# Attention over 64 keys: residual and bias as matmuls, the weighted values turned, a quotient over whole rows

## The chip, the cores and the metric

The kernel runs as one launch on the 8 cores of one Trainium2 chip. Each core runs the same program on its own order of the batches. The metric is device time in microseconds (us) of the slowest core, as the median of several executions. Each kernel also has one profiled execution, whose trace is read here on its slowest core (core 2). Engines: PE is TensorE (PEld are its weight loads), DVE is VectorE, ACT is ScalarE, POOL is GpSimd, SP is SyncE, which issues the DMAs.

## The reference

Two transformer blocks. The first cross-attention is what the change touches; the rest stays as it is.

```python
def _L0_xattn_ref(decoder_input, encoder_output, mask, Wq, bq, Wk, bk, Wv, bv, Wo, bo):
    B, S, D, H = (2, 512, 256, 16); K = D // H
    q = _split_heads(decoder_input @ Wq + bq)
    k = _split_heads(encoder_output @ Wk + bk)
    v = _split_heads(encoder_output @ Wv + bv)
    score = jnp.einsum('bhqd,bhkd->bhqk', q, k) / jnp.sqrt(jnp.float32(K))
    score = score * mask
    score = jnp.where(score == 0, jnp.float32(-1000000000.0), score)
    align = jax.nn.softmax(score, axis=-1)
    ctx = jnp.einsum('bhqk,bhkd->bhqd', align, v)
    return ctx.transpose(0, 2, 1, 3).reshape(decoder_input.shape[0], -1, D) @ Wo + bo

x = x + _L0_xattn_ref(_layernorm(x), ctx_1024, mask, Wq, ...)   # 16 batches, 512 rows, 64 keys, width 256
x = x + _L0_ffn_ref(_layernorm(x), ...)                         # a quantised FFN with maxima over all of x
x = x + _L1_xattn_ref(...)                                      # own batches alone from here
x = x + _L1_ffn_ref(...)                                        # routed experts
```

## The kernel before

Every core runs the first attention over all 16 batches, since the FFN behind it needs maxima over the whole of x; the stages behind (`ffn_in`, `tail`) are the same text before and after.

`first_attention` holds x in SBUF as 64 tiles of 128 rows by 256 (`g.res`) and goes through them in pairs, 32 units of 256 rows. Each engine's program is written out by hand as a loop over `n`. In iteration `n` an engine does a piece of several units at once, `live(n, LAG)` picks unit `n - LAG`: HT (1) turns the normalised rows, QP (2) makes the queries, SC (4) scores, mask and exponent, PT (5) turns the probabilities and weighs the values, OT (6) and OUT (7) the heads' output and its projection. One iteration is called a step below. The five engines meet only at semaphores; each runs its own list strictly in the order written.

High precision comes from splitting a number into two 16-bit parts, high and low, and taking three products (`PASSES`). ACT makes the high part by a copy, DVE the low part by a subtraction.

In a step of before, by line:

- PE: scores of the pair's two tiles (L379), the projection by Wo into bank 0 (L437), the turns of the two probability tiles (L391), the turn of the finished heads (L449), the weighing (L401), the turn of the normalised rows (L465), the queries (L477). There is one pair of banks for scores (`ps_s`), so the second tile's scores wait for the first tile's mask (`masked`).
- DVE: for each tile mask times scores (L627), the fill for masked places (L631), the row maximum (L638); for each tile the reciprocal of 16 row sums (L643) and the quotient (L647); for the pair the low parts of heads (L709), rows (L715) and queries (L720), the residual sum (L699), and the statistics of the new rows (L729).
- ACT: the exponent (L518), the copies of turned probabilities out of PSUM (L514), the normalised rows (L546), the high parts.
- POOL: adds the fill (L331), subtracts the maximum (L335), adds the projection's bias to x (L338).

In L401 the turned probabilities are the weights (128 by 128) and the values, with a column of ones for the row sum, stream past as 34 columns:

```python
last = nc.tensor.matmul(ps_v[:, 2 * pair:2 * pair + 2, :].rearrange("p h c -> p (h c)"),
                        probs_t[:, t, a], vbd[:, tile // TPB, pair], start=True, stop=True)
```

Before the first scores (n < 4) stand the loads, the statistics of the first tiles (L613), keys (L345, L596, L599), values (L366, stored by DVE at L606), and the keys spread over heads (`kbd`: high by ACT at L502, low by POOL at L317).

## Time and profile before

| | |
|---|---|
| median of 3 runs | 1006.6 us (1006.03 to 1006.96) |
| the profiled execution | 1007.27 us, span of its slowest core 1005.5 us |
| spans of the 8 cores | 996.6 to 1005.5 us |
| PE busy | 776.6 us, 77% of the span |
| DVE busy | 848.5 us, 84% |
| ACT busy | 544.3 us, 54% |
| POOL busy | 454.3 us, 45% |
| granted TensorE clock, mean of the core | 0.888 of full speed |

The span runs from the first to the last instruction of a core; the time has a little around it. A share of the span is a mean over stages that have different limits, so the first attention has to be read by itself. A busy PE is not a PE at its peak: its matmuls overlap, and their ends are modelled.

### The profile page before, as it was taken

To read this page: it belongs to the slowest core of one execution; us is meant where nothing else is said; L and a number is where in the kernel's file an instruction comes from. 1 tells how busy PE (TensorE), PEld (TensorE's weight loads), DVE (VectorE), ACT (ScalarE), POOL (GpSimd) and SP (SyncE) were. 2 spreads that over 40 slices of the span, in tenths; PEclk is the share of its full clock that TensorE was granted. 3 is DMA by queue.
4 is the path that set the end of the run, shared out by engine and by line. 5 is a ranking of instruction groups with operands and counts; after the bars stand their busy time and mean duration, and the time that the engine had idled before them with its cause. 6 is when DMAs were issued, how large, how long until landed. Compare 5 with 4: busy or idle time off the path is not lost. (4 is left out here: it accounts for less than half of the span.)

```text
span 1005.5 us, 16046 instructions; the slowest of 8 cores (996.6 to 1005.5 us)
## 1 busy us (share of the span) xinstructions
PE 776.6 (77%) x5848; PEld 558.5 (56%) x5848; DVE 848.5 (84%) x1480; ACT 544.3 (54%) x798; POOL 454.3 (45%) x287
## 2 busy tenths in 40 slices
PE   2657999999999999983466666645847696799995
PEld 0436888888888888872222222223416384456563
DVE  6887898999999999965999999993758774878886
ACT  5223565665566656531587888973834362334441
POOL 4034887888888888863899500001004102000000
PEclk8675788999999999977698999986978697999998
DMA  8600000000000000004222100000004100011101
GB/s 240 194 4 4 6 7 6 28 28 9 7 7 7 10 7 7 1 1 142 89 73 74 52 1 1 0 1 22 1 3 127 48 1 2 16 49 48 48 17 42
DMA packets 36791, 35.85 MB, mean 36 GB/s; under 512 B 12258, under 2 KB 33124, under 8 KB 36708
## 3 DMA queue, kind: packets, MB, share of 16 engines
q1 hardware_dynamic: 36516, 34.25, 11.2%
q8 instruction: 49, 0.80, 0.3%
q0 software_dynamic: 192, 0.52, 0.2%
q14 instruction: 34, 0.28, 0.1%
HBM read 24.28 MB, written 10.49 MB: 35 GB/s over the span
## 5 line engine op out<-in xcount | busy, mean ns | idle before, releaser
L331 POOL TENSOR_TENSOR first_probs<-first_probs,wide 128x1024 f32<-128x1024 f32 x64 | 150.8, 2356 | 101.6 <-DVE wide L631 101.6
L1007 PE MATMUL psum<-w_gu,ffn_in_h 128*128 128x512 f16 x384 | 98.9, 397 | 61.5 <-ACT ffn_in_h L1091 44.4
L401 PE MATMUL psum<-first_vbd,first_probs_t 128*128 128x34 f32 x1024 | 132.6, 288 | 11.1 <-DVE wide L647 11.0
L401 PEld LDWEIGHTS psum<-first_vbd,first_probs_t 128*128 128x128 f32 x1024 | 130.3, 206 | 17.5 <-issue 17.4
L335 POOL TENSOR_TENSOR first_probs<-first_probs,first_row_max 128x1024 f32<-128x1024 f32 x64 | 120.4, 1901 | 1.8 <-DVE first_row_max L638 1.8
L518 ACT ACTIVATE first_probs<-first_probs 128x1024 f32<-128x1024 f32 x64 | 67.5, 1058 | 83.4 <-POOL first_probs L335 83.4
L1101 ACT ACTIVATE ffn_x<-psum 128x1536 f16<-128x1536 f32 x64 | 94.4, 1476 | 25.0 <-DVE ffn_in_fold L1231 21.9
L1007 PEld LDWEIGHTS psum<-w_gu,ffn_in_h 128*128 128x128 f16 x384 | 33.8, 101 | 118.0 <-ACT ffn_in_h L1091 51.7
L1716 PE MATMUL psum<-res 128*128 128x512 f16 x408 | 96.6, 388 | 1.5 <-DVE wide L2037 1.5
L627 DVE TENSOR_TENSOR first_probs<-psum,first_mask 128x1024 f32<-128x1024 f32 x64 | 77.6, 1212 | 6.9 <-PE psum L379 6.8
L638 DVE TENSOR_REDUCE first_row_max<-first_probs 128x16 f32<-128x1024 f32 x64 | 77.6, 1213 | 4.6 <-POOL first_probs L331 1.3
L514 ACT COPY first_probs_t<-psum 128x512 f32<-128x512 f32 x128 | 68.9, 590 | 22.8 <-PE psum L391 22.7
L391 PE MATMUL psum<-ident,first_probs 128*128 128x128 f32 x512 | 72.8, 288 | 5.3 <-ACT first_probs L518 3.5
L928 POOL TENSOR_SCALAR res<-res,rstd,shift 128x256 f32<-128x256 f32 x64 | 76.6, 1211 | 0.0
L379 PE MATMUL psum<-wide,first_q_parts 64*128 64x256 f16 x768 | 57.5, 286 | 18.4 <-DVE first_probs L627 18.4
L391 PEld LDWEIGHTS psum<-ident,first_probs 128*128 128x128 f32 x512 | 60.5, 148 | 13.6 <-issue 9.4
L631 DVE TENSOR_SCALAR wide<-first_probs 128x1024 f32<-128x1024 f32 x64 | 65.7, 1027 | 2.2
L1716 PEld LDWEIGHTS psum<-res 128*128 128x128 f16 x408 | 40.5, 100 | 45.1 <-issue 5.8
L1231 DVE TENSOR_TENSOR ffn_in_fold<-ffn_in_fold 128x1536 f16<-128x1536 f16 (+2 forms) x96 | 61.8, 670 | 0.1
L1231 DVE TENSOR_TENSOR ffn_in_fold<-ffn_x 128x3072 f16<-128x3072 f16 x32 | 56.9, 1777 | 0.0
L2023 DVE SCALAR_TENSOR_TENSOR wide<-psum,tail_expert_w,wide 128x256 f32<-128x256 f32 x136 | 56.1, 476 | 0.1
L1730 PE MATMUL psum<-res 128*128 128x256 f16 x408 | 50.5, 274 | 5.7 <-DVE wide L2023 5.6
(308 smaller groups left out, 1598.4 us busy)
## 6 DMA issues: line engine op xcount, KB each, us to landing
res<-x SPq DMA_DIRECT2D x16, 512.0 KB, 9.9
h_spill<-res SPq DMA_DIRECT2D x32, 256.0 KB, 2.3
res<-expert_cols SPq DMA_DIRECT2D x17, 384.0 KB, 3.1
first_mask<-mask SPq DMA_DIRECT2D x32, 64.0 KB, 2.0
wide<-ctx_T SPq DMA_DIRECT2D x2, 512.0 KB, 8.8
x_spill<-res SPq DMA_DIRECT2D x2, 512.0 KB, 3.4
wide<-x_spill SPq DMA_DIRECT2D x2, 512.0 KB, 6.7
out<-wide SPq DMA_DIRECT2D x8, 128.0 KB, 1.9
```

The lines of the kernel that those rows point to most:

```text
L331: nc.gpsimd.tensor_tensor(v, v, fill[:, t], ALU.add).then_inc(s["filled"], 1)
L335: nc.gpsimd.tensor_tensor(v, v, bc(row_max[:, u % 2, t], 2, KEYS), ALU.subtract).then_inc(s["shifted"], 1)
L391: last = nc.tensor.transpose(ps_p[:, a], pair, g.ident32[:, :])
L401: last = nc.tensor.matmul(ps_v[:, 2 * pair:2 * pair + 2, :].rearrange("p h c -> p (h c)"), probs_t[:, t, a], vbd[:, tile // TPB, pair], st ...
L514: nc.scalar.copy(probs_t[:, t, pairs], ps_p[:, pairs]).then_inc(s["p_t_out"], 1)
L627: nc.vector.tensor_tensor(v, ps_s[:, :, :], bc(mask[:, u % MASKS, t], 1, HEADS), ALU.mult).then_inc(s["masked"], 1)
L638: nc.vector.tensor_reduce(row_max[:, u % 2, t], probs[:, u % 2, t], AX.X, ALU.max).then_inc(s["max"], 1)
L928: last = nc.gpsimd.tensor_scalar(g.res[:, u, :], g.res[:, u, :], g.rstd[:, u:u + 1], g.shift[:, u:u + 1], ALU.mult, ALU.add)
L1007: last = nc.tensor.matmul(g.psum[:, 3 * j + b, :], h16[:, n % 2, k, j, :], w_gu[:, 0, k, S * b:S * (b + 1)], start=(k == 0), stop=(k == KC ...
L1101: nc.scalar.activation(x[:, n % 2, j, GATE:UP + 1, :].rearrange("p m n -> p (m n)"), banks, ACT.Abs, scale=1.0 / WS)
L1231: nc.vector.tensor_tensor(folds[level - 1][:, :, :], of[:, :, 0:half], of[:, :, half:2 * half], ALU.max).then_inc(s[f"fold{level}"], 1)
L1716: last = nc.tensor.matmul(ps[:, 2 * (u % 2) + q, :], w[:, x % WBUF, a, at:at + INTER], h_t[:, b, k, c * S:(c + 1) * S], start=(k == 0 and ...
```

## The change

All of it is in `first_attention`; line numbers of the new kernel differ.

- **Weighing turned.** The values of a pair of heads (128 by 32) are now the weights, and the turned probabilities of both tiles stream past as 256 columns. The result stands as width by rows, so the turn of the heads (L449) goes. The row sum no longer is a column: a second product with `ones_pair` (128 by 32) writes it, repeated for all 16 columns of a head, into a bank of its own (`ps_d`). Each product fills 32 of the 128 output partitions. One weighing for the pair, not one per tile.
- **Quotient.** One reciprocal over the whole bank of row sums and one multiplication (`normalise`), for the pair.
- **Low part of the heads** on POOL, from SBUF, no longer on DVE.
- **Residual and bias** enter the projection's bank: x (f32) times a scaled identity, and two rows of bias (16-bit, high and low) times ones. ACT copies the sum back to x, scaled. DVE's residual sum and POOL's bias sum go.
- **Keys** keep their scale of 64 (SCALE makes up for it), so DVE needs one pass where it had two.
- **Values** are made for four batches at a time and stored by ACT (two copies of 128 by 512), no longer by DVE.
- **Spreading** of the keys, both parts, is ACT's, in 40 pieces over the steps up to n = 15, but for the low part of the first two batches, which DVE does (two instructions). POOL does none.
- **Loads** are issued in another order (x of two batches right behind the key weights), statistics are taken in three other portions, fewer of them ahead of the first scores (16, then 44).
- The order of the pieces within a step is another one on PE, ACT, DVE and POOL.

```diff
-    SCALE = 0.25 / WS
+    SCALE = 0.25 / (WS * WS)
-    BN_AT = {2: 9, 3: 9, 4: 10, 5: 10, 6: 10}
+    BN_AT = {2: 4, 3: 4, 4: 8, 5: 7, 6: 7, 7: 7, 8: 7, 9: 6, 10: 6}
-        ps_v = ps[:, 5, 0:PAIRS * 2 * VC].rearrange("p (h c) -> p h c", c=VC)
-        ps_o = ps[:, 6, :].rearrange("p (k n) -> p k n", k=KC)
+        ps_o = ps[:, 5, :].rearrange("p (k n) -> p k n", k=KC)
+        ps_d = ps[:, 6, :].rearrange("p (k n) -> p k n", k=KC)
...
# gpsimd
-                        pool.wait_ge(s["normed"], u + 1)
-                        rows = g.res[:, PAIR * u:PAIR * (u + 1), :]
-                        nc.gpsimd.tensor_tensor(rows, rows, bc(bias[:, :], 1, PAIR), ALU.add).then_inc(s["biased"], 1)
+                        if live(n, OT) and t == 0:
+                            u = n - OT
+                            pool.wait_ge(s["o_hi"], u + 1)
+                            nc.gpsimd.tensor_tensor(o_parts[:, u % 2, 1], heads_out[:, u % 2], o_parts[:, u % 2, 0], ALU.subtract).then_inc(s["o_lo"], 1)
...
# tensor
+                def weigh(u):
+                    pe.wait_ge(s["p_t_out"], 2 * PAIR * (u + 1))
+                    if u:
+                        pe.wait_ge(s["heads"], u)
+                    else:
+                        pe.wait_ge(s["v_stored"], B // VB)
+                    for m in range(KC):
+                        for bank in (ps_d, ps_o):
+                            for j in range(PAIRS // KC):
+                                pair, rows = PAIRS // KC * m + j, slice(2 * HD * j, 2 * HD * (j + 1))
+                                left = ones_pair[:, :] if bank is ps_d else vbd[:, PAIR * u // TPB, pair]
+                                last = nc.tensor.matmul(bank[rows, m, :], left, probs_t[:, :, PAIR_AT.index(pair), :], start=True, stop=True)
                     last.then_inc(s["av"], 1)
...
                         for t in range(PAIR):
+                            nc.tensor.matmul(ps_y[:, t], ident_ws[:, :], g.res[:, PAIR * u + t, :], start=True, stop=False)
+                            nc.tensor.matmul(ps_y[:, t], g.ones_rows[:, :], bias_parts[:, :], start=False, stop=False)
                             for k in range(KC):
                                 for i, (a, b) in enumerate(PASSES):
                                     last = nc.tensor.matmul(ps_y[:, t], o_parts[:, u % 2, a, k, P * t:P * (t + 1)], wo[:, b, k],
-                                                            start=(k == 0 and i == 0), stop=(k == KC - 1 and i == 2))
+                                                            start=False, stop=(k == KC - 1 and i == 2))
...
# scalar
+                    if live(n, OUT):
+                        u = n - OUT
+                        act.wait_ge(s["projected"], u + 1)
+                        nc.scalar.activation(g.res[:, PAIR * u:PAIR * (u + 1), :], ps_y[:, :, :], ACT.Copy, scale=1.0 / WS).then_inc(s["residual"], 1)
...
# vector
-                def normalise(u, t):
-                    tile = PAIR * u + t
-                    dve.wait_ge(s["av"], tile + 1)
-                    nc.vector.reciprocal(row_sum[:, t], ps_v[:, :, HD]).then_inc(s["recip"], 1)
-                    dve.wait_ge(s["recip"], tile + 1)
+                def normalise(u):
+                    dve.wait_ge(s["av"], u + 1)
+                    nc.vector.reciprocal(inverse[:, :, :], ps_d[:, :, :]).then_inc(s["recip"], 1)
+                    dve.wait_ge(s["recip"], u + 1)
                     if u >= 2:
-                        dve.wait_ge(s["o_t"], u - 1)
-                    nc.vector.tensor_tensor(heads_out[:, u % 2, t].rearrange("p (h d) -> p h d", d=HD), ps_v[:, :, 0:HD],
-                                            bc(row_sum[:, t], 2, HD), ALU.mult).then_inc(s["heads"], 1)
+                        dve.wait_ge(s["o_lo"], u - 1)
+                    nc.vector.tensor_tensor(heads_out[:, u % 2], ps_o[:, :, :], inverse[:, :, :], ALU.mult).then_inc(s["heads"], 1)
```

What stands where. First VectorE, one step in the middle of the loop. `wide` is a buffer that holds the fill, the heads' parts and, after the change, the inverse row sums. Before:

```order
L627 TENSOR_TENSOR first_probs<-psum,first_mask 128x1024
L631 TENSOR_SCALAR wide<-first_probs 128x1024
L699 SCALAR_TENSOR_TENSOR res<-psum,res 128x512
L627 TENSOR_TENSOR first_probs<-psum,first_mask 128x1024
L631 TENSOR_SCALAR wide<-first_probs 128x1024
L638 TENSOR_REDUCE first_row_max<-first_probs 128x16
L643 RECIPROCAL first_row_sum<-psum 128x16
L647 TENSOR_TENSOR wide<-psum,first_row_sum 128x256
L709 TENSOR_TENSOR wide<-psum,wide 128x512
L638 TENSOR_REDUCE first_row_max<-first_probs 128x16
L715 TENSOR_TENSOR first_h_parts<-psum,first_h_parts 128x512
```

The same step of VectorE after the change:

```order
L648 TENSOR_TENSOR first_probs<-psum,first_mask 128x1024
L652 TENSOR_SCALAR wide<-first_probs 128x1024
L648 TENSOR_TENSOR first_probs<-psum,first_mask 128x1024
L652 TENSOR_SCALAR wide<-first_probs 128x1024
L663 RECIPROCAL wide<-psum 128x512
L667 TENSOR_TENSOR wide<-psum,wide 128x512
L659 TENSOR_REDUCE first_row_max<-first_probs 128x16 x2
L712 SCALAR_TENSOR_TENSOR first_q_parts<-psum,query_bias,first_q_parts 128x256 x2
L718 TENSOR_TENSOR first_h_parts<-psum,first_h_parts 128x512
L743 BN_STATS stats<-res 128x6 x2
```

The residual sum (L699) and the low part of the heads (L709) are gone, the four small quotient instructions (L643 and L647, twice a step) have become two large ones (L663, L667), and these now stand ahead of both row maxima.

Then TensorE, from the last weighing of one step to the second scores of the next. Before:

```order
L477 MATMUL psum<-first_h_parts,wq 128x256 x12
L401 MATMUL psum<-first_vbd,first_probs_t 128x34 x8
L379 MATMUL psum<-wide,first_q_parts 128x256 x12
L437 MATMUL psum<-wo,wide 128x256 x12
L391 MATMUL psum<-ident,first_probs 128x128 x8
L449 MATMUL psum<-ident,wide 128x128 x4
L379 MATMUL psum<-wide,first_q_parts 128x256 x12
```

After, from the weighing on; its first four products, with `ones_pair`, stand just ahead of these rows, and the L378 are the scores of the first and of the second tile:

```order
L406 MATMUL psum<-first_probs_t,first_vbd 32x256 x4
L406 MATMUL psum<-first_probs_t,first_ones_pair 32x256 x4
L406 MATMUL psum<-first_probs_t,first_vbd 32x256 x4
L378 MATMUL psum<-wide,first_q_parts 128x256 x12
L436 MATMUL psum<-res,first_ident_ws 128x256
L437 MATMUL psum<-first_bias_parts,ones_rows 128x256
L440 MATMUL psum<-wo,wide 128x256 x6
L436 MATMUL psum<-res,first_ident_ws 128x256
L437 MATMUL psum<-first_bias_parts,ones_rows 128x256
L440 MATMUL psum<-wo,wide 128x256 x6
L392 MATMUL psum<-ident,first_probs 128x128 x8
L378 MATMUL psum<-wide,first_q_parts 128x256 x12
```

The weighing now holds 16 products of 256 columns and stands whole at the step's end; the projection (L436, L437, L440, once for each tile of the pair) has grown by two products a tile, and still stands between the two tiles' scores.

## Rows read from the trace of the kernel before

**Rows 1.** Stretches: PE, PEld, DVE, ACT, POOL busy (instructions); clock, DMA share, GB/s.

```profile
0.00:62.00 62.00, 29.16 (x328) 17.41 (x328) 49.17 (x127) 21.44 (x36) 13.33 (x19) 0.80 0.62 176
62.00:170.00 108.00, 92.59 (x686) 79.02 (x687) 89.75 (x148) 52.68 (x90) 77.42 (x38) 0.72 0.02 5
170.00:437.00 267.00, 255.08 (x2439) 224.21 (x2439) 259.13 (x403) 159.12 (x273) 230.68 (x120) 0.99 0.04 11
437.00:464.00 27.00, 22.23 (x160) 19.46 (x157) 14.45 (x28) 7.88 (x13) 9.65 (x5) 0.81 0.01 1
```

**Rows 2.** Timeline of VectorE over one step: start us, length us, what.

```profile
199.95 1.21 DVE L627 TENSOR_TENSOR first_probs<-psum,first_mask 128x1024 f32<-128x1024 f32 x1
...
201.80 0.69 DVE L699 SCALAR_TENSOR_TENSOR res<-psum,res 128x512 f32<-128x512 f32 x1
202.40 1.22 DVE L627 TENSOR_TENSOR first_probs<-psum,first_mask 128x1024 f32<-128x1024 f32 x1
203.65 1.24 DVE L631 TENSOR_SCALAR wide<-first_probs 128x1024 f32<-128x1024 f32 x1
...
205.94 0.24 DVE L643 RECIPROCAL first_row_sum<-psum 128x16 f32<-128x16 f32 x1
206.22 0.42 DVE L647 TENSOR_TENSOR wide<-psum,first_row_sum 128x256 f32<-128x256 f32 x1
206.56 0.68 DVE L709 TENSOR_TENSOR wide<-psum,wide 128x512 f16<-128x512 f32 x1
207.35 1.22 DVE L638 TENSOR_REDUCE first_row_max<-first_probs 128x16 f32<-128x1024 f32 x1
...
211.15 1.21 DVE L627 TENSOR_TENSOR first_probs<-psum,first_mask 128x1024 f32<-128x1024 f32 x1
```

**Rows 3.** Timeline of TensorE, the same step.

```profile
201.97 1.09 PE L391 MATMUL psum<-ident,first_probs 128*128 128x128 f32 x8
202.90 1.87 PE L401 MATMUL psum<-first_vbd,first_probs_t 128*128 128x34 f32 x16
...
208.66 0.83 PE L379 MATMUL psum<-wide,first_q_parts 64*128 64x256 f16 x12
209.42 1.48 PE L437 MATMUL psum<-wo,wide 128*128 128x256 f16 x12
```

**Rows 4.** Timeline of GpSimd, the same step.

```profile
201.96 2.38 POOL L331 TENSOR_TENSOR first_probs<-first_probs,wide 128x1024 f32<-128x1024 f32 x1 [0.89 <-DVE wide L631]
...
207.28 3.76 POOL L335 TENSOR_TENSOR first_probs<-first_probs,first_row_max 128x1024 f32<-128x1024 f32 x2
211.00 1.29 POOL L338 TENSOR_TENSOR res<-res,first_bias 128x512 f32<-128x512 f32 x1
```

**Rows 5.** Groups by line, VectorE's reciprocals: total busy us, mean ns of one.

```profile
L768 DVE RECIPROCAL ffn_in_block_inv<-ffn_in_block_step 128x48 f32<-128x48 f32 x3 | 1.4, 453 | 0.1
L1966 DVE RECIPROCAL tail_scores<-tail_scores 128x128 f32<-128x128 f32 x1 | 1.0, 954 | 0.0
L132 DVE RECIPROCAL rstd<-rstd 128x64 f32<-128x64 f32 x1 | 0.6, 553 | 0.3 <-ACT rstd L118 0.3
```

**Rows 6.** Three lines of VectorE: ns min/median/max, first and last start us.

```profile
L627 DVE TENSOR_TENSOR first_probs<-psum,first_mask x64: 1205/1212/1226, 61.9 to 439.5; 128x1024 f32<-128x1024 f32 x64
...
L631 DVE TENSOR_SCALAR wide<-first_probs x64: 693/798/4456, 63.2 to 440.7; 128x1024 f32<-128x1024 f32 x64
...
L729 DVE BATCH_NORM_STATS2 stats<-res x64: 407/414/428, 124.7 to 463.8; 128x6 f32<-128x256 f32 x64
```

**Rows 7.** Groups by line, VectorE, the first 62 us; last: idle before, and its releaser.

```profile
L613 DVE BATCH_NORM_STATS2 stats<-res 128x6 f32<-128x256 f32 x44 | 14.8, 408 | 1.7 <-DMA res<-x 1.7
L606 DVE TENSOR_TENSOR first_vbd<-psum,first_parity 128x256 f32<-128x256 f32 x16 | 6.4, 421 | 4.3 <-PE psum L366 4.3
L599 DVE TENSOR_TENSOR first_k_parts<-wide,first_k_parts 128x512 f16<-128x512 f32 x4 | 6.2, 1540 | 0.1
```

More of the change, by code:

```diff
@@ L194, in first_attention @@
     ctx_t = spare.take(F32, KC, B * KEYS)
-    heads_out = late.take(F32, 2, PAIR, D)
+    heads_out = late.take(F32, 2, KC, COLS)
     o_parts = late.take(F16, 2, 2, KC, COLS)
@@ L479, in _ @@
                         last.then_inc(s["q"], 1)
+                    if live(n, HT):
+                        u = n - HT
+                        pe.wait_ge(s["normed"], u + 1)
+                        if u:
+                            pe.wait_ge(s["h_lo"], u)
+                        if n >= OUT:
+                            pe.wait_ge(s["residual"], n - OUT + 1)
+                        for t in range(PAIR):
+                            for k in range(KC):
+                                last = nc.tensor.transpose(ps_h[:, k, P * t:P * (t + 1)], normed[:, u % 2, t, P * k:P * (k + 1)], g.ident32[:, :])
+                        last.then_inc(s["h_t"], 1)
+                    if n == 2:
+                        pe.wait_ge(s["w_lo"], 3)
+                        pe.wait_ge(s["value_bias"], 2)
+                        values(0)
+                    if n == 3:
+                        pe.wait_ge(s["ctx_lo"], 2)
+                        keys(1, 0)
+                        keys(1, 1)
+                        values(1)
+                    if n == SC:
+                        pe.wait_ge(s["k_lo"], 2 * KC)
+                        values(2)
+                        values(3)
                     if live(n, PT):
-                        weigh(n - PT, 1)
+                        weigh(n - PT)
             @block.scalar
@@ L518, in exponent, with query_hi @@
                     nc.scalar.activation(probs[:, u % 2, t], probs[:, u % 2, t], ACT.Exp, scale=SCALE).then_inc(s["exp"], 1)
+                def query_hi(u):
+                    act.wait_ge(s["q"], u + 1)
+                    if u >= 2:
+                        act.wait_ge(s["scores"], PAIR * (u - 1))
+                    for m in range(KC):
+                        last = nc.scalar.activation(q_parts[:, u % 2, 0, m], ps_q[:, m], ACT.Identity, bias=g.query_bias[:, m:m + 1])
+                    last.then_inc(s["q_hi"], 1)
@@ L563, in _ @@
-                    if live(n, QP):
-                        u = n - QP
-                        act.wait_ge(s["q"], u + 1)
-                        if u >= 2:
-                            act.wait_ge(s["scores"], PAIR * (u - 1))
-                        if u == 0:
-                            act.wait_ge(s["head_tables"], 2)
-                        for m in range(KC):
-                            last = nc.scalar.activation(q_parts[:, u % 2, 0, m], ps_q[:, m], ACT.Identity, bias=g.query_bias[:, m:m + 1])
-                        last.then_inc(s["q_hi"], 1)
@@ L686, in _ @@
-                    if n in BN_AT:
-                        for tile in range(measured, measured + BN_AT[n]):
-                            last = measure(tile)
-                        measured += BN_AT[n]
-                        if measured == NT:
-                            finish(2, last)
                     if live(n, SC):
                         mask_and_fill(n - SC, 0)
-                    if live(n, OUT):
-                        u = n - OUT
-                        dve.wait_ge(s["projected"], u + 1)
-                        dve.wait_ge(s["biased"], u + 1)
-                        rows = g.res[:, PAIR * u:PAIR * (u + 1), :]
-                        nc.vector.scalar_tensor_tensor(rows, ps_y[:, :, :], 1.0 / WS, rows, ALU.mult, ALU.add).then_inc(s["residual"], 1)
```

321 lines of the change are left out of this document (155 added, 166 removed).

## The prediction

> **What bounds the kernel now.** I read the busy time by stretch first [rows 1]. The first attention ends at about 464 us, and nothing behind it changes, so only its steps count. In the even part, from 170 to 437 us, VectorE is busy 259 of 267 us and TensorE 255 of 267; GpSimd has 231, ScalarE 159. Two engines are full, so an edit has to be priced on both. The timeline of one step then shows what fills VectorE: the first mask of a step starts at 199.95 and that of the next at 211.15 [rows 2], 11.20 us for a pair of tiles, with instructions end to end. The masks run from 61.9 to 439.5 [rows 6]; that last one is the second tile of its pair, 2.45 behind the first [rows 2], so 31 steps take 375.1 us. At 11.20 they would take 347.2; the other 28 us lie in the first steps, where keys and statistics are still made and the clock is at 0.72 [rows 1]. Three things can move: the 62 us in front, the 28 of the first steps, and 31 times the step.
>
> **What leaves VectorE.** By starts [rows 2]: the residual sum 0.60 (201.80 to 202.40), two small reciprocals of 0.28 each, two quotients of 0.34 each, the low part of the heads about 0.60 as well (0.68 long, as L699). Together 2.44 us a step.
>
> **What comes.** One multiplication of 128 by 512, like L699 0.68 long, 0.60 from start to start. And one reciprocal of 512 elements for a row, where there were two of 16. The trace has no reciprocal of that size, but three others [rows 5]: 48 elements 453 ns, 64 elements 553, 128 elements 954. From 64 to 128 that is 6.27 ns an element, from 48 to 64 6.25; the 16 elements out of PSUM took 0.24 [rows 2], on the same line. An instruction of VectorE that is not a reciprocal takes 1.22 for 1024 [rows 2], about 1.2 ns an element. So the price for 512 goes with elements: 0.954 + 384 x 0.00626 = 3.36 us. Bounds: 0.24, if the size did not matter, and 3.4. I take 3.36, since three rows lie on the line. The repeated row sums make VectorE invert each of them 16 times over.
>
> The Trainium skill (VectorE: DVE Perf Modes, section "First, the fixed hardware budget") has the reciprocal as an iterated divide with a repeat count of 8. By that, at the page's 0.96 GHz, 512 elements would take an estimated 4.27 us, and the sum below would come out 28 us higher (31 x 0.9). The rows give 6.25 ns and not 8.3, so the sum goes by the rows.
>
> VectorE's own work is then 11.20 - 2.44 + 3.36 + 0.60 = 12.7 us a step. That alone is a loss of 1.5. But the order decides more.
>
> **TensorE's new products.** The weighing now is 16 f32 products of 256 columns. In the trace an f32 product is two instructions: the program has 8 in L401, the trace 16 [rows 3]. No row has an f32 product that long. From below: a 16-bit product of 256 columns, 1.48 / 12 = 0.12 [rows 3]. From above: the f32 turns, 128 columns and one instruction each, follow each other in (202.90 - 201.97) / 8 = 0.116 [rows 3]; twice the columns and two instructions make 0.465. I take 0.465, since that row too is f32. Whether products on different 32 output partitions overlap is the second unknown. L379 works on two halves of the array, and its 12 instructions of 256 columns take 0.83 where the 12 of L437 take 1.48 [rows 3], so halves overlap. Here each product's two instructions need the same part and the next product has another, so I take an overlap of two: 16 x 0.465 / 2 = 3.72 us, between 0.98 (0.123 each, by twos) and 7.44 (none, dear). It replaces twice 1.87.
>
> The Trainium skill (TensorEngine Tiling (Array Packing), section "Key Properties") lets different tiles of the array work in parallel; by it the case without overlap below could not happen. The trace agrees for halves by rows (0.83 against 1.48); no row shows quarters by columns.
>
> The projection gets, for each tile, an f32 product (0.465) and a bias product (0.12): 1.48 + 2 x 0.59 = 2.66, between 1.97 and 2.66. The turn of the heads goes, 4 of the 0.116.
>
> **The two chains.** Waits close them; I add durations. Chain 1: the weighing of a pair waits for the heads of the pair before it, that is, for the multiplication. Behind it TensorE has, in order, the first scores 0.83, the projection 2.66, the first turn 1.09, and only then the second scores 0.83 [rows 3]. VectorE's second mask (1.22) waits for them, behind it stand the fill (0.70, its shortest [rows 6]), the reciprocal 3.36 and the multiplication 0.68, which releases the next weighing. Sum: 3.72 + 0.83 + 2.66 + 1.09 + 0.83 + 1.22 + 0.70 + 3.36 + 0.68 = 15.1. Chain 2 goes over GpSimd: first row maximum 1.22, subtraction 3.76 / 2 = 1.88, low part of the heads (like L338, 1.29 [rows 4]), which the projection waits for, 2.66, turn 1.09, scores 0.83, mask, fill, reciprocal, multiplication 5.96: 14.9. TensorE's rows overlap the next by 0.16 (201.97 + 1.09 against 202.90 [rows 3]), hand-overs add about 0.03 each (203.62 to 203.65 [rows 2]): I take 14.9 for both. Neither closed so tightly before, where the small quotients stood apart and a low part stayed on VectorE.
>
> What else is edited hides. ScalarE gets the copy of the sum and keeps 159 of 267 us busy [rows 1] in a longer step; GpSimd trades L338 for an equal one. If ScalarE were late, the copies for the second turn would be next; they lie off both chains.
>
> **The clock.** TensorE now waits where VectorE inverts: its work is about 10.7 (255 / 267 of 11.2) - 0.5 for the heads' turn - 3.7 + 3.7 for the weighing + 1.2 for the projection = 11.4 of 14.9, so 77%, where before it had 96% at a granted 0.99 [rows 1]. Stretches with more waiting show 0.81 (82% busy) and 0.72 (86%) [rows 1]. It lies between 0.99 and 0.81; I take 0.95. TensorE's part of chain 1 is 9.1 us, so that costs 9.1 x (1/0.95 - 1) = 0.5. The step: 15.4.
>
> **Front, first steps, end.** In front VectorE loses 6.4 + 4.3 us of value stores and their waits, 28 of the 44 statistics move behind the first mask (28 x 14.8 / 44 = 9.4), and L599, 1.54 long where the same shape takes 0.68, is no longer held up while GpSimd spreads keys: 3.4 [rows 7]. That is 23.5; I take -24, between -15 and -32. The first steps' 28 us extra: 30 statistics stay and 18 more come, but GpSimd's spreading goes, which held the fill up to 4.46 [rows 6]. The new step leaves VectorE 2.7 idle, about as much as 8 statistics. I take 20: -8. Behind the last mask 24 us follow [rows 6], now with two more reciprocals: +7.
>
> **The sum.** 31 x (15.4 - 11.2) = +130, -24, -8, +7: +105. The span of 1005.5 becomes 1110.5. The profiled execution took 1007.3, 0.7 more than the median, so the median goes from 1006.6 to about 1111.
>
> **Rivals.**
> - *Cheap f32* (0.11): the products cost as 16-bit ones. Then the projection is 1.97, chain 2 is 14.2 and keeps the step at about 14.1, at full clock: 31 x 2.9 - 25 = +65, so 1071. Against it: the f32 turns at 0.116 for half the columns.
> - *No overlap* (0.07): the 16 products run one by one, 7.44. Chain 1 is 18.6: 31 x 7.4 - 25 = +204, so 1211. Against it: L379.
> - *The clock falls* (0.09): 0.81 through the loop costs 2.1 a step: 17.0, 31 x 5.8 - 25 = +155, so 1162; part of the way there up to 1140 counts as the forecast.
> - *The other side* (0.03): the large reciprocal costs no more than the small one, 0.24. Chain 1 is then 11.8: 31 x 0.6 - 24 - 8 = -13, so 994. It decides at a step of 12.2, a reciprocal of 0.7, like any pass of that size. Against it stand the three sizes on one line.
>
> **Numbers.** The forecast has 0.70, with a range of its own from 1080 to 1140 (clock from 0.99 to 0.90, step from 14.8 to 16, front by 8 either way). From 1060 to 1140 it holds cheap f32 too, together 0.8; left out are no overlap, the fallen clock and the other side. 0.2% is 2 us, about what a measurement can tell: faster 0.03, same 0.01, slower 0.96, since every case but one ends far above.
>
> **What would show it.** The reciprocal (L663) at 3.4; masks (L648) 15 apart; VectorE idle ahead of the second mask; the weighing (L406) 3.7 a pair and waiting for the multiplication; L436 waiting for GpSimd; the first mask near 38 us. A reciprocal under 0.8, or a step that is as long as VectorE's 12.7, would make the forecast wrong.

## The result, and the profile after

The changed kernel takes 1103.2 us (median of 4 executions, 1102.8 to 1106.0), the kernel before 1006.7 in the same session: a ratio of 1.097, interval 1.095 to 1.099. It is slower by 97 us where the forecast said 104. Executions in which the cores of one die ran at a lower clock than the other's are left out of every time below. The profiled execution took 1103.06 us, its span is 1101.2, and its slowest core is 7.

By stretch, the same columns as [rows 1]: the front, the first steps, the even steps.

```profile
0.00:41.00 41.00, 21.41 (x176) 12.75 (x176) 23.59 (x67) 20.34 (x38) 3.70 (x18) 0.79 0.90 259
41.00:170.00 129.00, 82.30 (x806) 57.48 (x806) 107.08 (x173) 64.45 (x113) 69.52 (x35) 0.85 0.03 6
170.00:526.00 356.00, 263.51 (x2460) 177.27 (x2462) 286.17 (x303) 177.12 (x306) 223.50 (x117) 0.90 0.03 8
```

No engine is full any more. In the even part VectorE is busy 286 of 356 us and TensorE 264, where both had 95% and more in [rows 1]. A step that is longer than its busiest engine's work is a closed chain of waits, and one step shows it whole. VectorE first (start, length, what, idle before and its releaser), to compare with [rows 2]:

```profile
239.53 1.22 DVE L648 TENSOR_TENSOR first_probs<-psum,first_mask 128x1024 f32<-128x1024 f32 x1 [2.40 <-PE psum L378]
...
241.39 3.35 DVE L663 RECIPROCAL wide<-psum 128x512 f32<-128x512 f32 x1
244.78 0.69 DVE L667 TENSOR_TENSOR wide<-psum,wide 128x512 f32<-128x512 f32 x1
245.39 2.33 DVE L659 TENSOR_REDUCE first_row_max<-first_probs 128x16 f32<-128x1024 f32 x2
...
254.50 1.23 DVE L648 TENSOR_TENSOR first_probs<-psum,first_mask 128x1024 f32<-128x1024 f32 x1 [2.40 <-PE psum L378]
```

GpSimd in the same step, against [rows 4]:

```profile
246.67 1.90 POOL L334 TENSOR_TENSOR first_probs<-first_probs,first_row_max 128x1024 f32<-128x1024 f32 x1 [2.76 <-DVE first_row_max L659]
248.53 1.16 POOL L338 TENSOR_TENSOR wide<-wide 128x512 f16<-128x512 f32 x1
```

TensorE, against [rows 3]:

```profile
245.62 0.64 PE L406 MATMUL psum<-first_probs_t,first_ones_pair 128*32 128x256 f32 x8 [1.83 <-DVE wide L667]
246.04 0.64 PE L406 MATMUL psum<-first_probs_t,first_vbd 128*32 128x256 f32 x8
246.47 0.64 PE L406 MATMUL psum<-first_probs_t,first_ones_pair 128*32 128x256 f32 x8
246.91 0.64 PE L406 MATMUL psum<-first_probs_t,first_vbd 128*32 128x256 f32 x8
...
249.75 0.70 PE L436 MATMUL psum<-res,first_ident_ws 128*128 128x256 f32 x2 [1.44 <-POOL wide L338]
...
251.25 0.60 PE L436 MATMUL psum<-res,first_ident_ws 128*128 128x256 f32 x2
251.78 0.28 PE L437 MATMUL psum<-first_bias_parts,ones_rows 32*128 32x256 f16 x1
...
252.66 1.04 PE L392 MATMUL psum<-ident,first_probs 128*128 128x128 f32 x8
253.63 0.83 PE L378 MATMUL psum<-wide,first_q_parts 64*128 64x256 f16 x12
```

Read by starts, this is the prediction's chain 2: second mask and fill 1.86 (239.53 to 241.39), reciprocal 3.39, multiplication 0.61, first row maximum 1.28, subtraction 1.86, low part 1.22, projection 2.91, first turn 0.97, second scores 0.87, and the next second mask at 254.50. The sum is 14.97, and each row starts when the one before it ends. TensorE stands 1.44 us at the projection, waiting for GpSimd, and VectorE 2.40 at the second mask, waiting for TensorE. The 1.44 us are what chain 1, which comes to the same projection by way of the weighing, has to spare.

The lines that answer to [rows 5, 6]: the large reciprocal, all second and first masks with the idle time ahead of them, and the last statistics.

```profile
L663 DVE RECIPROCAL wide<-psum 128x512 f32<-128x512 f32 x32 | 107.2, 3350 | 4.6 <-PE psum L406 4.6
L648 DVE TENSOR_TENSOR first_probs<-psum,first_mask 128x1024 f32<-128x1024 f32 x64 | 78.1, 1220 | 84.7 <-PE psum L378 84.7
```
```profile
L648 DVE TENSOR_TENSOR first_probs<-psum,first_mask x64: 1194/1224/1225, 40.9 to 531.1; 128x1024 f32<-128x1024 f32 x64
```
```profile
L743 DVE BATCH_NORM_STATS2 stats<-res x64: 404/410/428, 102.3 to 561.6; 128x6 f32<-128x256 f32 x64
```

Two more mask rows part the loop: the ninth step starts at 174.88, the last at 526.40.

```profile
174.88 1.23 DVE L648 TENSOR_TENSOR first_probs<-psum,first_mask 128x1024 f32<-128x1024 f32 x1
...
526.40 1.23 DVE L648 TENSOR_TENSOR first_probs<-psum,first_mask 128x1024 f32<-128x1024 f32 x1 [1.43 <-PE psum L378]
```

So the last 23 steps took (526.40 - 174.88) / 23 = 15.28 each. In front, VectorE's statistics went from 44 to 16 and its value stores are gone, as [rows 7] lets one see:

```profile
L634 DVE BATCH_NORM_STATS2 stats<-res 128x6 f32<-128x256 f32 x16 | 5.5, 402 | 0.0
```

### The profile page after: what moved, and what is told of

It is laid out like the page before. It is cut to its first block and busy times, and to the rows that moved or that the text cites. A ratio compares the mean times of both kernels' runs of the same rounds, so it can differ in the third digit from the quotient of the medians.

```text
span 1101.2 us, 15872 instructions; the slowest of 8 cores (1087.6 to 1101.2 us)
## 1 busy us (share of the span) xinstructions
PE 767.3 (70%) x5864; PEld 480.1 (44%) x5864; DVE 875.2 (79%) x1339; ACT 576.8 (52%) x862; POOL 434.3 (39%) x284
## 5 line engine op out<-in xcount | busy, mean ns | idle before, releaser
L406 PE MATMUL psum<-first_probs_t,first_ones_pair 128*32 128x256 f32 x512 | 55.8, 508 | 88.6 <-DVE wide L667 87.8
L663 DVE RECIPROCAL wide<-psum 128x512 f32<-128x512 f32 x32 | 107.2, 3350 | 4.6 <-PE psum L406 4.6
L392 PE MATMUL psum<-ident,first_probs 128*128 128x128 f32 x512 | 70.2, 282 | 20.5 <-ACT first_probs_t L527 18.2
L563 ACT CAST wide<-wide 128x512 f16<-128x512 f32 x32 | 19.8, 620 | 113.1 <-DVE wide L667 113.1
L659 DVE TENSOR_REDUCE first_row_max<-first_probs 128x16 f32<-128x1024 f32 x64 | 74.9, 1208 | 2.7 <-POOL first_probs L328 2.7
L378 PE MATMUL psum<-wide,first_q_parts 64*128 64x256 f16 x768 | 59.3, 293 | 21.6 <-DVE first_probs L648 13.4
L392 PEld LDWEIGHTS psum<-ident,first_probs 128*128 128x128 f32 x512 | 58.2, 144 | 29.5 <-issue 27.0
L406 PEld LDWEIGHTS psum<-first_probs_t,first_ones_pair 128*32 128x32 f32 x512 | 19.5, 134 | 103.7 <-issue 100.5
L436 PE MATMUL psum<-res,first_ident_ws 128*128 128x256 f32 x128 | 45.7, 442 | 19.4 <-POOL wide L338 19.3
```

The lines of the kernel that those rows point to most:

```text
L392: last = nc.tensor.transpose(ps_p[:, a], pair, g.ident32[:, :])
L406: last = nc.tensor.matmul(bank[rows, m, :], left, probs_t[:, :, PAIR_AT.index(pair), :], start=True, stop=True)
L659: nc.vector.tensor_reduce(row_max[:, u % 2, t], probs[:, u % 2, t], AX.X, ALU.max).then_inc(s["max"], 1)
L663: nc.vector.reciprocal(inverse[:, :, :], ps_d[:, :, :]).then_inc(s["recip"], 1)
```

## The experiments

The theory: the step is the closed chain 2, the reciprocal and the projection each stand in it once, and the weighing does not. The rivals: TensorE is slow by its f32 products; the lower clock makes the step; VectorE is simply full; the turned product itself costs the time. Steps are read at the first or second mask of two pairs that follow each other.

**e1_no_division.** One line; the division is left out.

```diff
-                    nc.vector.reciprocal(inverse[:, :, :], ps_d[:, :, :]).then_inc(s["recip"], 1)
+                    nc.vector.tensor_scalar(inverse[:, :, :], ps_d[:, :, :], 1.0 / 400, None, ALU.mult).then_inc(s["recip"], 1)
```

> VectorE's large reciprocal is replaced by a plain pass of the same 512 elements a row, a product with a constant; the division is left out, and so the heads are not normalised by their sums. If the step of the changed kernel is the closed chain over GpSimd and the projection (14.97 us a step), in which the reciprocal's 3.35 us stands once, the step falls by 3.35 - 0.69 = 2.66 to 12.3, and the time by 31 x 2.66 = 82, and a little more where TensorE waits less and keeps its clock: 1010 to 1024. If TensorE's new f32 products or its lower clock are what makes the step long, nothing of that changes and the time stays above 1090.

1014.7 us; against before 1.008 (1.005 to 1.011). The second masks:

```profile
248.78 1.23 DVE L648 TENSOR_TENSOR first_probs<-psum,first_mask 128x1024 f32<-128x1024 f32 x1 [2.40 <-PE psum L378]
...
261.10 1.22 DVE L648 TENSOR_TENSOR first_probs<-psum,first_mask 128x1024 f32<-128x1024 f32 x1 [2.40 <-PE psum L378]
```

The step is 12.32; 14.97 - 2.66 is 12.31. VectorE still idles 2.40 ahead of the second mask: the chain is the same, shorter by the one link. 88 of the 97 us hang on this instruction. TensorE's products were untouched, so they do not make the step by themselves.

**e2_projection_late.** In TensorE's loop the projection moves behind the second scores; nothing else.

```diff
-                    if live(n, OUT):
-                        u = n - OUT
-                        pe.wait_ge(s["o_lo"], u + 1)
...
                     if live(n, PT):
                         turn(n - PT, 0)
                     if live(n, SC):
                         score(n - SC, 1)
+                    if live(n, OUT):
+                        u = n - OUT
+                        pe.wait_ge(s["o_lo"], u + 1)
...
                     if live(n, PT):
                         turn(n - PT, 1)
```

> One part of the order alone: TensorE does the projection behind the second scores of the step, not ahead of them; no operation is added or taken away. If the closed chain sets the step, the second mask then no longer waits for the projection and, through it, for GpSimd's low part of the heads: chain 2 is open, chain 1 is some 10.5, and VectorE's own 12.7 with some waits for GpSimd is left, 13 to 13.9 a step: 31 x (15.2 - 13.5) = 53 less, 1040 to 1070. If the reciprocal costs its own length on a full VectorE whatever the order, or the f32 products fill TensorE, the order changes nothing: 1098 to 1108.

1059.4 us. The second masks no longer wait, and come 13.62 apart:

```profile
241.24 1.21 DVE L648 TENSOR_TENSOR first_probs<-psum,first_mask 128x1024 f32<-128x1024 f32 x1
...
253.75 1.18 DVE L652 TENSOR_SCALAR wide<-first_probs 128x1024 f32<-128x1024 f32 x1
254.86 1.21 DVE L648 TENSOR_TENSOR first_probs<-psum,first_mask 128x1024 f32<-128x1024 f32 x1
256.10 1.81 DVE L652 TENSOR_SCALAR wide<-first_probs 128x1024 f32<-128x1024 f32 x1
```

With not one instruction less, 44 us come back: the order is part of the loss. VectorE now hardly has a gap, 310 of the 315 us from 170 to 485 are busy; its two fills, 0.69 at their shortest, take 1.18 and 1.81 here, beside GpSimd's passes, and the step is longer than its own 12.7 by that.

**e3_weigh_twice.** All 16 products of the weighing are done a second time into the same banks.

```diff
-                    for m in range(KC):
+                    for m in [*range(KC), *range(KC)]:
                         for bank in (ps_d, ps_o):
```

> The 16 f32 products of the weighing are done twice over into the same banks, the output unchanged. If chain 2 over GpSimd is the longer one, as its 14.97 a step says, chain 1 with its weighing of 1.72 (13.1 in all) has 1.8 us of slack and takes in another 1.72: the time grows by less than 10 us (the clock may even be held up by it). If chain 1 is as long as chain 2, as the prediction had it with a weighing of 3.7, every step is longer by 1.72: 31 x 1.72 = 53, 1150 to 1160.

1142.9 us, 40 more: far from under 10, and near the rival's 53. The masks tell more than the time. Between 228.92 and 244.11 the step is 15.2, between 244.11 and 261.00 it is 16.9:

```profile
228.92 1.23 DVE L648 TENSOR_TENSOR first_probs<-psum,first_mask 128x1024 f32<-128x1024 f32 x1 [0.32 <-PE psum L378]
...
244.11 1.23 DVE L648 TENSOR_TENSOR first_probs<-psum,first_mask 128x1024 f32<-128x1024 f32 x1 [0.32 <-PE psum L378]
...
261.00 1.22 DVE L648 TENSOR_TENSOR first_probs<-psum,first_mask 128x1024 f32<-128x1024 f32 x1 [2.01 <-PE psum L378]
```

One of the long steps (columns as in [rows 1]; the clock, here 0.90, is the third from the right; from 215 to 232 us it is 1.00):

```profile
283.00:300.00 17.00, 13.64 (x141) 9.58 (x140) 12.20 (x14) 7.58 (x13) 9.61 (x5) 0.90 0.02 5
```

And TensorE in that step:

```profile
288.62 0.64 PE L406 MATMUL psum<-first_probs_t,first_ones_pair 128*32 128x256 f32 x8 [3.36 <-DVE wide L667]
289.05 1.03 PE L406 MATMUL psum<-first_probs_t,first_vbd 128*32 128x256 f32 x8
289.78 1.16 PE L406 MATMUL psum<-first_probs_t,first_ones_pair 128*32 128x256 f32 x8
290.63 1.16 PE L406 MATMUL psum<-first_probs_t,first_vbd 128*32 128x256 f32 x8
...
292.89 0.64 PE L406 MATMUL psum<-first_probs_t,first_ones_pair 128*32 128x256 f32 x8
```

TensorE has waited 3.36 us for the multiplication. The first eight start 0.43 ahead of the next, as at 2.4 GHz; then they come up to 0.85 apart, as at 1.2 GHz, and from 292.89 on 0.43 again. That costs the 1.7 us. At full clock the doubling costs 15.2 - 14.97 = 0.2, so chain 1 with a single weighing is 15.2 - 1.72 = 13.5, and chain 2 is the longer one. The 1.44 us that chain 1 has to spare in the changed kernel say the same: 14.97 - 1.44 = 13.5. One run tells the two readings apart without the clock:

**e12_twice_filled.** The doubled weighing, with 8 products ahead of it in TensorE's wait, into a bank that is free then.

```diff
                     pe.wait_ge(s["p_t_out"], 2 * PAIR * (u + 1))
+                    if u > 1:
+                        for _ in range(8):
+                            nc.tensor.matmul(ps[:, 3, :], g.ident16[:, :], wq[:, 0], start=True, stop=True)
                     if u:
                         pe.wait_ge(s["heads"], u)
```

> The weighing twice over, as in the run with the doubled weighing, and ahead of it 8 products of 512 columns (1.7 us) in TensorE's wait for the multiplication; their result is used by nothing. There the steps at full clock took 15.2 us, and those in which the second part of the weighing fell to half clock 16.9. If the doubled weighing costs time by the clock, and chain 1 had the slack that the 15.2 shows, the steps are 15.2 throughout, the clock of the even part is about 0.98, and the last mask starts some 25 us earlier: 1105 to 1122. If chain 1 is simply longer by the second weighing, the steps stay at 16.9 whatever the clock: 1138 to 1150.

1109.0 us, 34 less with more work on TensorE:

```profile
170.00:526.00 356.00, 319.06 (x3416) 206.60 (x3416) 284.79 (x304) 177.49 (x307) 226.02 (x118) 0.99 0.03 8
```

Clock 0.99 and steps of 15.1 (second masks at 285.08 and 300.18). That the weighing paces the step is refuted, and so is the prediction's equality of the two chains.

**e6_filled_wait.** The same fill, 12 products, on the changed kernel with its single weighing.

> TensorE does 12 further 16-bit products of 512 columns, some 2.6 us, into the empty bank of the turned products, where it otherwise waits for the multiplication ahead of each weighing; their result is used by nothing. If the stretches at half clock are what lifts the step from 14.97 to 15.3 and more, they go, and 31 x 0.35 and a little in the first steps come back: 1086 to 1097. If the half clock falls only on work that is not on the chain, the time stays at 1100 to 1106; if the fill delays the weighing, it grows.

1105.4 us: the range of the first case is missed, that of the second, a half clock off the chain, holds. The fill does what it should:

```profile
170.00:526.00 356.00, 303.37 (x2771) 193.37 (x2769) 292.56 (x306) 178.06 (x307) 227.17 (x119) 0.99 0.03 8
```

The granted clock of the even part goes from 0.90 to 0.99, and the steps are 14.97 but for two of 16.5. The last mask starts at 527.6 and not at 531.1, 3.5 us earlier in the profiled cores. What stands behind it took 575.8 us (1103.4 - 527.6) where it took 570.1 before. Of these 5.7 us, 4.6 lie ahead of the last statistic, which starts at 562.7 and not at 561.6: at the end the last weighing has no multiplication left to wait for, and its 12 products (545.50 to 548.19) hold it up. The rest, some 1 us, between two profiles of different cores, is not settled. So the lower clock is no more than some 0.3 us a step here, because it mostly falls on work with something to spare; it is not what makes the step.

**e5_residual_undone.** Residual and bias go back to VectorE and GpSimd.

```diff
-                            nc.tensor.matmul(ps_y[:, t], ident_ws[:, :], g.res[:, PAIR * u + t, :], start=True, stop=False)
-                            nc.tensor.matmul(ps_y[:, t], g.ones_rows[:, :], bias_parts[:, :], start=False, stop=False)
...
+                        nc.vector.scalar_tensor_tensor(rows, ps_y[:, :, :], 1.0 / WS, rows, ALU.mult, ALU.add).then_inc(s["residual"], 1)
...
+                            nc.gpsimd.tensor_tensor(rows, rows, bc(bias[:, :], 1, PAIR), ALU.add).then_inc(s["biased"], 1)
```

> One part of the change undone: residual and bias no longer enter the projection's bank by products; VectorE adds the projection to the residual between its two masks, as before the change, and GpSimd adds the bias, beside the low part of the heads. If the projection stands in the closed chain with its measured 2.80 us, it is 1.5 now and chain 2 is 13.7; VectorE's own work becomes 13.3 and GpSimd's 11.1, and the two hold each other up a little: a step of 13.7 to 14.5 where it was 15.2, 31 x 1.0 = 31 less, 1060 to 1085. If the f32 products of the residual lay beside other work, the undoing only loads VectorE: 1100 to 1115.

1086.5 us, just over the range, 17 less and not 31; the steps go around 14.6. The chain is shorter, but VectorE is full at once:

```profile
170.00:500.00 330.00, 217.11 (x2251) 157.86 (x2248) 318.71 (x319) 162.04 (x277) 253.58 (x137) 0.92 0.03 8
```
```profile
L650 DVE TENSOR_SCALAR wide<-first_probs 128x1024 f32<-128x1024 f32 x28 | 41.5, 1480 | 1.0
```

319 of 330 us, and its fills take 1.48 on average where they have 0.69 alone: GpSimd does some 11.2 us a step (253.58 of 330) and they meet it more often. The expectation had "a little" for this; it was the larger half.

**e4_scalar_inverts.** ScalarE inverts, between the step's two exponents, and VectorE only multiplies.

```diff
+                def invert(u):
+                    act.wait_ge(s["av"], u + 1)
...
+                    nc.scalar.activation(inverse[:, :, :], ps_d[:, :, :], ACT.Ln).then_inc(s["recip"], 1)
+                    act.wait_ge(s["recip"], 2 * u + 1)
+                    nc.scalar.activation(inverse[:, :, :], inverse[:, :, :], ACT.Exp, scale=-1.0).then_inc(s["recip"], 1)
```

> ScalarE inverts the row sums, as the exponential of minus their logarithm, two passes of 512 elements of about 0.62 each at the end of the step before; VectorE keeps the multiplication alone. If the reciprocal on the closed chain makes the loss, it costs VectorE nothing now and ScalarE has room (177 of 356 us busy): chain 2 falls from 14.97 to 11.6, and GpSimd and VectorE, about 10 us of work each with waits for one another, leave a step of 11.5 to 12.2: 31 x (15.2 - 12) = 99 less, 995 to 1015. If the large reciprocal was not on the path, the time stays above 1090.

1041.8 us, ratio to before 1.034 (1.029 to 1.039): 61 less than the changed kernel, but 27 over the upper end. ScalarE shows what my sum had left out:

```profile
L539 ACT ACT_TABLE_LOAD x32 | 41.1, 1283 | 0.6
```

Each exponential behind a logarithm loads a table, and the logarithm (L537) another 32 times, 1.28 us each, twice a step. The Trainium skill (ScalarE: Activation LUTs, section "Table sets: the hidden batching unit") has one set with both functions, and so one load for the pair. The trace does not agree: 64 loads. Behind a table load the second exponent and the copies of the turned probabilities come late; steps are 12.2 to 13.8. In the long ones TensorE also runs some of its work at half clock (the query product, L459, takes 2.36 us where it has 1.47), and the two were not run apart.

The short ones show a path that chain 2 of the prediction leaves out. With the reciprocal gone from VectorE, the first row maximum is done at 310.01 (308.80 + 1.21), but the subtraction waits until GpSimd itself has added the second fill:

```profile
308.37 2.38 POOL L328 TENSOR_TENSOR first_probs<-first_probs,wide 128x1024 f32<-128x1024 f32 x1 [2.27 <-DVE wide L662]
...
310.70 1.91 POOL L334 TENSOR_TENSOR first_probs<-first_probs,first_row_max 128x1024 f32<-128x1024 f32 x1
```

Second mask to this addition 2.04, addition 2.33, and from the subtraction on as in chain 2: that is the 12.2, where the sum had 11.6. In e1 the addition and the row maximum end at almost the same time.

**e11_no_division_late.** The edits of e1 and e2 together; no division.

> The two edits of the first two runs together: a product with a constant in place of the reciprocal (the division is left out) and the projection behind the second scores. If each worked on a sum of its own, the step would be 14.97 - 2.66 - 1.37 = 10.9. If both work on the same closed chain, another limit is next once it is open, VectorE's 10.0 with its waits for GpSimd at the fills: 11.5 to 11.9 a step, and 31 x 0.5 = 15 less than without the division alone: about 1000.

1009.8 us in one execution. The step is 11.85 (first masks at 249.82 and 261.67), where a sum of the two gains would be 10.9:

```profile
249.82 1.23 DVE L648 TENSOR_TENSOR first_probs<-psum,first_mask 128x1024 f32<-128x1024 f32 x1
...
261.67 1.22 DVE L648 TENSOR_TENSOR first_probs<-psum,first_mask 128x1024 f32<-128x1024 f32 x1
```

Both edits open the same chain, and other waits are next behind it. The time came out 10 higher than expected: the last mask starts at 441.9 where it was 445.7 in e1, so most of what 23 shorter steps bring is lost again in the first ones.

**e7_front_alone.** The front of the changed kernel with the steps of the kernel before: `vbd` has its columns of ones again, `weigh`, `normalise`, the turn of the heads, residual, bias and low part are those of before, and ScalarE stores the values into the wider rows:

```diff
-                        out = vbd[:, VB * v:VB * (v + 1), :, HD * e:HD * (e + 1)]
+                        out = vbd[:, VB * v:VB * (v + 1), :, VC * e:VC * e + HD]
```

> The new front (order of the loads, values stored by four batches on ScalarE, keys spread by ScalarE in pieces, statistics spread over the first steps) with the steps of the kernel before: sums as a column of the values, small reciprocals, the heads turned on TensorE, residual on VectorE, bias on GpSimd, the low part of the heads on VectorE. If the loss is all in the step and the front brings its own gain, the first mask comes near 37 to 41 instead of 62, the step is 11.2 to 11.4, and the time is 1006.6 - 21 and some us more for the statistics moved into the first steps: 985 to 997. If what the front gains is given back in the first steps, the time is 1003 to 1010.

996.6 us, ratio 0.991 (0.988 to 0.994): 1% under the kernel before.

```profile
L655 DVE TENSOR_TENSOR first_probs<-psum,first_mask x64: 1205/1215/1226, 36.8 to 428.2; 128x1024 f32<-128x1024 f32 x64
```

The first mask comes 25 us earlier than in [rows 6], the last one 11; the steps are 11.2 to 11.4, and the first ones, with the statistics and the spreading, give back most of the 14 between.

**e8_front_reordered.** The same pieces in another order on the four engines.

> The kernel of the run before with the independent pieces of a step in another order: TensorE turns the first probabilities ahead of the projection and the second scores ahead of the turn of the heads, and ScalarE and VectorE move their pieces accordingly; no work is added or taken away. If VectorE and GpSimd, which hold each other up on the fills, set the step of 11.2, the order gains only in the first steps and at the end: 980 to 993. If TensorE's order is what sets the step, it is either clearly under 11.0 or over 11.6, by 31 times the difference.

1018.4 us, a miss, in the direction of the rival that I gave it: the steps are 12.1. TensorE turns h and the heads there ahead of the second turn and the first weighing, and VectorE waits for the weighings (8.4 us ahead of its small reciprocals between 200 and 400 us) and for GpSimd's additions of the fill (5.2). An order that I took to be harmless costs 0.9 a step.

**e9_sums_once.** The turned product, but each sum inverted once: the sums of a tile's heads stand on a few rows of one quarter, 128 elements a row for all; the inverses are spread by products.

```diff
+                    for j in range(PAIRS // KC):
+                        for m in range(KC):
+                            for t in range(PAIR):
+                                pair, rows = PAIRS // KC * m + j, slice(32 * (PAIR * m + t), 32 * (PAIR * m + t + 1))
+                                last = nc.tensor.matmul(ps_d[rows, 0, 0:P], ones_pair[:, j, :], probs_t[:, t, PAIR_AT.index(pair), :],
+                                                        start=(j == 0), stop=(j == PAIRS // KC - 1))
...
+                            last = nc.tensor.matmul(ps_d[:, m, P * t:P * (t + 1)], spreader[:, PAIR * m + t, :], inverse[:, :], start=True, stop=True)
...
+                    nc.scalar.copy(widened[:, :, :], ps_d[:, :, :]).then_inc(s["widened"], 1)
...
+                    nc.vector.reciprocal(inverse[:, :], ps_d[:, 0, 0:P]).then_inc(s["recip"], 1)
...
-                    nc.vector.reciprocal(inverse[:, :, :], ps_d[:, :, :]).then_inc(s["recip"], 1)
```

> The changed kernel, in its order, with each row sum inverted once and not 16 times over: the weighing puts the sums of a tile's heads on a few rows (16 products of 128 columns into four quarters), VectorE inverts 128 elements a row ahead of the first mask, TensorE spreads the inverses by four f32 products of 128 columns, ScalarE copies them out (0.6) for the multiplication. By the reciprocals of 48, 64 and 128 elements 0.95 us stand in place of 3.35, and not behind the second mask. Chain 2 loses the 3.35 and gets the spreading of about 0.9: 12.5 to 12.9 a step, 31 x 2.4 = 74 less, 1020 to 1040. If the spreading or the copy is dearer than that, or the chain is another one, the time is above 1045.

1058.4 us, ratio 1.051 (1.047 to 1.054): above the range. The reciprocals cost what they should (30.1 us for 32, 941 ns each), but the step is 13.08 at full clock, not 12.5 to 12.9, and 14.6 in about every third step, in which VectorE idles 4.20 and not 2.72 ahead of the second mask:

```profile
251.66 1.22 DVE L678 TENSOR_TENSOR first_probs<-psum,first_mask 128x1024 f32<-128x1024 f32 x1 [2.72 <-PE psum L383]
...
264.74 1.23 DVE L678 TENSOR_TENSOR first_probs<-psum,first_mask 128x1024 f32<-128x1024 f32 x1 [2.72 <-PE psum L383]
...
279.30 1.23 DVE L678 TENSOR_TENSOR first_probs<-psum,first_mask 128x1024 f32<-128x1024 f32 x1 [4.20 <-PE psum L383]
```

The chain through GpSimd and the projection is still closed in this order, and as in e4 its subtraction waits for GpSimd's own addition of the second fill (266.77, 2.37 long) and not for the row maximum, done at 268.42. The 12.2 of that path and 0.89 for the spreading are the 13.08; the expectation had taken the path over the row maximum. In the long step the granted clock is 0.89 (264 to 279.3 us), where the one before has 1.00 (250 to 264).

**e10_sums_once_reordered.** The pieces of e9 in this order within a step, the low part of the heads on VectorE:

```
PE    scores 0, projection, turn 0, spreading, scores 1, h turned, turn 1, query product, weighing
ACT   residual out, copies 0, inverses out, h high, copies 1, heads high, query high, normed, exponentials
DVE   mask and fill 0, statistics, mask and fill 1, heads, h low, max 0, heads low, max 1, query low, reciprocal
POOL  fills added, maxima subtracted
```

> The kernel of the run before, with the pieces of a step in another order on the four engines and the low part of the heads on VectorE between the two row maxima. VectorE's own work is some 10.7, GpSimd's 8.5, TensorE's about 10. If only the closed chains kept the changed kernel from its full engines, a step comes to 10.7 to 11.0, the first steps are shorter too, and the time is 970 to 988, under both kernels. If VectorE and GpSimd hold each other up on the fills as in the kernel before, the step stays at 11.2 or more: 990 to 1000. If the turned product itself is what cannot run in less, it stays above 1006.

970.4 us, ratio 0.964 (0.961 to 0.967): under both kernels.

```profile
299.95 1.16 DVE L695 TENSOR_TENSOR first_probs<-psum,first_mask 128x1024 f32<-128x1024 f32 x1
301.14 0.69 DVE L699 TENSOR_SCALAR wide<-first_probs 128x1024 f32<-128x1024 f32 x1
...
310.94 1.16 DVE L695 TENSOR_TENSOR first_probs<-psum,first_mask 128x1024 f32<-128x1024 f32 x1
```
```profile
170.00:400.00 230.00, 227.88 (x2707) 174.89 (x2706) 213.98 (x291) 163.48 (x289) 187.00 (x84) 1.00 0.04 9
```

The step is 10.99, the clock 1.00, and now TensorE is full, 228 of 230 us. The fills take 0.69. What the order and what the move of the low part each bring was not run apart.

## Why the prediction was right, and where its sizes were off

**The reciprocal** was right: 3.36 forecast, 3.350 measured over 32, so the price goes with the elements of a row up to 512, and the 4.27 of the other reading is out. e1 shows that it stands in the step with its full length.

**Chain 2** was right: 14.9 forecast, 14.97 measured, each link within 0.25 of what was written (the projection, 2.66 forecast and 2.91 measured, is the furthest off); VectorE idles 2.40 ahead of the second mask (2.7 forecast). e1 and e2 show it from two sides.

**Chain 1** failed, at the step "I take an overlap of two: 16 x 0.465 / 2 = 3.72". The four eights of the weighing start 0.43 apart, and an eight is four f32 products. One such product on the whole array takes 0.53 (L436, 251.25 to 251.78), where the forecast had 0.465: four together take no longer than one alone, so all four quarters overlap, and the weighing takes 1.72. Chain 1 is 13.5 and not 15.1 (e3, e12). It changed nothing in the sum, because the other chain was priced apart and came out as long.

**The clock** was put at 0.95 with 0.5 us a step; it was 0.90 and cost at most 0.31 (15.28 - 14.97). What it costs depends on where it falls: some 0.3 a step in the changed kernel, 1.7 in a long step with the doubled weighing.

**The sum.** Front: forecast -24, measured 40.9 - 61.9 = -21. Steps: forecast 31 x 4.2 = +130, measured 31 x (15.28 - 11.20) = +126. First steps: forecast -8. The prediction read their extra time before as 28, with the last pair's two masks 2.45 apart. They are 4.0 apart there, and the first of them starts at 435.44:

```profile
435.44 1.23 DVE L627 TENSOR_TENSOR first_probs<-psum,first_mask 128x1024 f32<-128x1024 f32 x1
```

So the 31 steps took 435.4 - 61.9 = 373.5, and the extra was 26.3. After the change the first eight steps took 174.9 - 40.9 = 134.0, that is 11.8 more than eight even ones, so -14.5: the term that was furthest off. I take it that the statistics found more room beside the new waits than I gave them; no run takes this apart. End, from the last pair's first mask to its last statistic: 561.6 - 526.4 = 35.2 against 463.8 - 435.4 = 28.4, +7 as forecast. The rest of the program: 539.6 against 541.7, -2. Together +96, where +105 was forecast.

**The rivals.** Cheap f32 is out by the 0.53 of L436, where a 16-bit product takes 0.12 [rows 3]. No overlap is out by the four products in 0.43. The clock fell to 0.90 and not to 0.81. The other side had its point of decision at a step of 12.2, a reciprocal of 0.7. e1 has a pass of 0.69 and a step of 12.32, and takes 1014.7, 8 more than before: the point was put nearly right, the time a little too low. Its step of 11.8 would hardly have come: in e4, where the inversion is off VectorE, the path over GpSimd's addition holds the step at 12.2.

## What to carry to other kernels

When no engine is full and the step is still long, add the links from one wait back to itself; an instruction in such a ring costs its whole length, until another path is the longest, and moving one piece past another can bring back half of what removing one does (44 us against 88 here). A layout that repeats a value over rows or partitions so that the next step may be plain makes a price per element count that many times, as the reciprocal's did here: invert first, repeat after. And judge the order on the chip: here it was worth 44 us in one kernel and cost 22 in another with the same work.

## What the runs showed of the hardware

- f32 products of 256 columns with 32 output rows each, on four different quarters, took 0.43 us for four; one on the whole array took 0.53.
- In e3 TensorE's clock fell to half after it had waited 3.36 us, over the work behind the wait (0.43 to 0.85 from one eight to the next); products that nobody reads, put into the wait, kept the even part at 0.99 (e12, e6).
- A logarithm and an exponential in turns loaded a table each time, 1.28 us (e4, 64 loads in 32 steps).
- VectorE's fill, 0.69 alone, took 1.81 beside GpSimd's passes in a step of e2, and on average 1.48 in e5, where GpSimd has 11.2 us of work a step.
